# A decoder layer on one core: an output projection half a step sooner, its norm spread over three half steps, and an up product that trades places with two transposes

## The chip, the cores and the metric

The kernel runs on one core of a Trainium2 chip. The metric is the device time of one execution in microseconds, the median of several runs. The core's engines are PE (TensorE: matrix products and transposes), DVE (VectorE), ACT (ScalarE), POOL (GpSimd) and SP (SyncE, which here only issues DMAs). They run side by side, each through its own queue in order, and wait for one another on semaphores.

## What is computed

One decoder layer with the norm behind each part, for `x` of (2, 256, 128): 2 batches, 256 rows, width 128. Cut to what matters:

```python
x = layernorm(x + self_attention(x))          # 16 heads of width 8
x = layernorm(x + cross_attention(x, ctx))    # 512 keys, mask, 16 heads of width 8
x = layernorm(x + ffn(x))
# ffn: logits = x @ gate_w + gate_b; the 2 best of 8 experts, softmax over these two
#      out    = sum_e combine[:, e] * (gelu(x @ w1[e] + b1[e]) @ w2[e] + b2[e])
#      shared = gelu(x @ ws1 + bs1) @ ws2 + bs2;  ffn = out + shared
```

The change concerns the end of the cross attention of batch 0 (its output projection `@ wo`, the residual and the norm) and the place where batch 1's normed rows enter the feed-forward part.

## The kernel before, in words

**Cross attention** goes in 16 steps `r` (2 batches x 8 pairs of heads). Each step has two halves. In a half PE computes transposed scores (`scores_t`, 128 keys x 256 queries, lines 942 and 950) for ACT, which takes the exponential (line 695), and, two steps ahead, plain scores (`scores(r + 2, q)`, line 921) for DVE, which takes a row maximum over 512 keys (`row_max`, line 1315, two of them in a half). POOL negates and splits the maxima of a whole step (`neg_max`, lines 482 and 483), and PE turns them (line 799) as a further row of the transposed scores. `values` (line 965) multiplies the exponentials by the context's values into bank 6; ACT copies them (line 617), PE transposes them (`o0` to `o7`, line 983), and DVE divides by the sums (`take_out`, lines 1322 and 1324) into `att2` (in `region_x`).

**What sets the order.** It is written out by hand. Four dictionaries, `v_after_t0`, `v_after_t1`, `a_after_t0` and `a_after_t1`, say which further tile PE makes after the first (t0) or the second (t1) half of a step, for DVE (`v_`) or for ACT (`a_`). The same dictionaries build the lists `v_tiles` and `a_tiles`; a tile's number in its list gives its PSUM bank (three in rotation for DVE, four for ACT), and PE may start a tile only when the one three (or four) numbers back was read.

**Around the change.** `o3` completes the attention of batch 0, in the second half of step 10. `att2_t0` (line 783) transposes it, ACT copies it with a bias (line 710), `wo0` (line 792) is the output projection, and DVE adds the residual into `res` (`add_residual`, line 1282) and takes the norm's moments (`norm`, lines 1250, 1258, and `vare`, line 1261). POOL raises `vare` to the power −0.5 (`inv_sqrt`, line 458), and DVE scales the rows (`norm_end`, line 1268, two instructions, into `x2` in `region_n`). `x2_t0` turns them, in step 13. POOL also subtracts the high part of the feed-forward weights from the weights (`weights_low`, line 474, 1.28 us each) between its small instructions; `chunks` says in which step.

**Feed forward.** For each expert: up products (`up`, line 1090), ACT's gelu (line 600), a split into a high and a low part (line 610 on ACT or 1466 on DVE, and 1476 on DVE), down products (`down`, line 1114), and sums on DVE. PE runs `down(s)`, then perhaps a turned tile (`between`, helper `turn_other`), then `up(s + 4)`. For batch 1, `wo1` (line 792), its norm (`norm_end(4, ...)`) and the transposes `x2_t1` (line 783) come in this part; later `comb_t1` (line 1147) turns the experts' weights of batch 1, which DVE has computed (`router_weights`, up to line 1365).

Of the kernel before, what the change touches and what calls it, by code (L numbers as in the profile page):

```python
# [10 lines left out]
ALU = mybir.AluOpType  # L11
# [59 lines left out]
def decoder_layer(nc, x_t_w, x_tok, ctx_w, cols, rows, b2_rows, mask, w1, w2, heads, weights, out):  # L71
    with ExitStack() as ctx:
        def sb(name, shape, dt=F32):
            return ctx.enter_context(nc.sbuf_tensor(name, shape, dt))

        def sem(name):
            return ctx.enter_context(nc.semaphore(name))

        def views(region, *shapes):

            out, at = [], 0
            for shape in shapes:
                n = 1
                for k in shape:
                    n *= k
                v = region[:, at:at + n]
                names = "abcd"[:len(shape)]
                if len(shape) > 1:
                    v = v.rearrange(f"p ({' '.join(names)}) -> p {' '.join(names)}", **dict(zip(names, shape)))
                out.append(v)  # L90
                at += n
            assert at <= region.shape[1]
            return out
# [41 lines left out]
        res = sb("res", [P, NT, P])  # L135
# [4 lines left out]
        x1 = sb("x1", [P, NT, P])  # L140
# [20 lines left out]
        x2, x2_t = views(region_n, (NT, P), (B, S))  # L161
# [53 lines left out]
        x1_ready, x1_half, x2_ready = sem("x1_ready"), sem("x1_half"), sem("x2_ready")  # L215
# [5 lines left out]
        v_full, v_free = sem("v_full"), sem("v_free")  # L221
# [15 lines left out]

        v_after_t0 = {4: "qx8", 6: "qx10", 8: "qx12", 10: "qx14", 12: "wo0", 14: "gate0"}  # L240
        v_after_t1 = {0: "out_w1", 2: "q1"}
        for i in range(STEPS - 2):
            v_after_t1[2 * i + 4] = f"o{i}"
        v_after_t1[LAST - 1] = f"o{STEPS - 2}"
        a_after_t0 = {0: "att_t1", 1: "qx4", 2: "x1_t1", 3: "qx6"}
        a_after_t1 = {11: "att2_t0", 13: "x2_t0"}
        v_tiles = [("S", r, q, s) for r in range(2) for q in range(QT) for s in range(2)]
        a_tiles = ["qm0"]
        for r in range(LAST):
# [14 lines left out]
        v_no = {what: k for k, what in enumerate(v_tiles)}  # L264
# [22 lines left out]
        SECOND = 2 * FIRST  # L287
        THIRD = SECOND + HC * (EX - FIRST)
# [8 lines left out]
        def gelus(s):  # L297
            return sum(3 - groups[g][2] for g, hc in steps[:s + 1])
# [459 lines left out]
        def _(pe):  # L758
# [317 lines left out]
            def up(s):  # L1076
                g, hc = steps[s]
                o, b, n = groups[g]
                if s >= 4:
                    pe.wait_ge(gelu_done, gelus(s - 4))  # L1080
                if s < THIRD:
                    pe.wait_ge(wl_ready, 2 * o + 1)
                if s in (0, SECOND):
                    pe.wait_ge(x2l_ready, s // SECOND + 1)

                for i in range(3 - n):
                    w = slice((hc + i) * P, (hc + i + 1) * P)
                    cols = slice(i * n * S, (i + 1) * n * S)
                    for k, (lhs, rhs) in enumerate(((w_high, x2h), (w_high, x2l), (w_low, x2h))):
                        mm = pe.matmul(bank[s % 4][:, cols], lhs[2 * o][:, w],  # L1090
                                       rhs[:, b:b + n, :].rearrange("p b n -> p (b n)"), start=(k == 0), stop=(k == 2))
                mm.then_inc(up_ready, 1)
# [27 lines left out]
            def turn_last():  # L1120

                for q in range(QT):
                    pe.wait_ge(acc_done, len(groups) + q)
                    pe.transpose(bank[q][:, 0:P], acc[:, 1, q * P:(q + 1) * P], ident).then_inc(fin_full, 1)
# [46 lines left out]
            mm.then_inc(comb0_full, 1)  # L1171
            up(3)
            turn_other("att2_t1")
            between = {0: "wo1", 2: "x2_t1", 4: "gate1", SECOND + 1: "comb_t1", THIRD + 3: "fin0"}
            for s in range(TOTAL):
                if steps[s][0] == 2 and s == last_step[1] + 1:
                    pe.wait_ge(comb0_free, 1)
                down(s)
                if s in between:
                    turn_other(between[s])  # L1180
                if s + AHEAD < TOTAL:
                    up(s + AHEAD)
            turn_last()
        @block.vector
        def _(dve):
            chain = [0]

            def link(ins):

                chain[0] += 1  # L1190
                ins.then_inc(v_chain, 1)
                dve.wait_ge(v_chain, chain[0])
# [54 lines left out]
            def norm(b, src):  # L1247

                for q in range(QT):
                    dve.bn_stats(stats[:, 2 * b + q, :], src[:, q, :]).then_inc(v_chain, 1)  # L1250
                chain[0] += 2
                dve.wait_ge(v_chain, chain[0])
                norm_moments(b)
# [10 lines left out]
            def norm_end(k, b, dst, done, src):  # L1264
                dve.wait_ge(rstd_ready, k)
                for q in range(QT):
                    t = 2 * b + q
                    ins = dve.tensor_scalar(dst[:, t, :], src[:, q, :], mv[:, t, 0:1], rstd[:, t:t + 1],
                                            ALU.subtract, ALU.mult)
                    if q == 0:  # L1270
                        ins.then_inc(v_chain, 1)
                        chain[0] += 1
                ins.then_inc(done, 1)

            def of_batch(tile, b):
                return tile[:, 2 * b:2 * b + 2, :]

            def in_tiles(psum):
                return psum[:, 0:S].rearrange("p (q n) -> p q n", q=QT)

            def add_residual(b, psum, base, free, count):
                dve.tensor_tensor(of_batch(res, b), in_tiles(psum), base, ALU.add).then_inc(free, 1)
                dve.wait_ge(free, count)
                norm(b, of_batch(res, b))
# [65 lines left out]
            def router_end(b):  # L1350
                two = slice(2 * b, 2 * b + 2)
                dve.wait_ge(e2_ready, b + 1)
                link(dve.tensor_scalar(den[:, two], e2[:, two], 1.0, None, ALU.add))
                link(dve.reciprocal(gw[:, two, 0], den[:, two]))
                link(dve.tensor_tensor(gw[:, two, 1], e2[:, two], gw[:, two, 0], ALU.mult))
# [13 lines left out]
            def take_tile(what):  # L1369
                psum, count = v_bank(what), v_no[what] + 1  # L1370
                dve.wait_ge(v_full, count)
                if what.startswith("qx"):
                    a = int(what[2:]) % PAIRS
                    dve.tensor_copy(qx_t[:, a:a + 2, :].rearrange("p a q -> p (a q)"), psum[:, :]).then_inc(v_free, 1)
                elif what == "out_w1":
                    dve.wait_ge(xtok_ready, 1)
                    add_residual(1, psum, xtok[:, :, :], v_free, count)
                elif what == "q1":
                    dve.tensor_tensor(qf[:, 0, :].rearrange("p (q n) -> p q n", q=QT), in_tiles(psum),
                                      rw("bq").unsqueeze(1).broadcast_to([P, QT, P]), ALU.add).then_inc(v_free, 1)  # L1380
                elif what == "wo0":
                    dve.wait_ge(base_ready, 1)
                    add_residual(0, psum, of_batch(x1, 0), v_free, count)
                elif what == "gate0":
                    dve.wait_ge(a_free, a_no["x2_t0"] + 1)
                    router(0, psum, v_free, count)
                    x2_low(0)
                else:
                    if what == f"o{STEPS - 2}":
                        dve.wait_ge(v_free, v_no[f"o{STEPS - 3}"] + 1)  # L1390
                    take_out(int(what[1:]), psum, v_free)
# [5 lines left out]
            for r in range(LAST):  # L1397
                if r + 2 < LAST:
                    row_max(r + 2, 0)
                if r in v_after_t0:  # L1400
                    take_tile(v_after_t0[r])
                if r + 2 < LAST:
                    row_max(r + 2, 1)
                if r == 12:
                    norm_end(3, 0, x2, x2_ready, of_batch(res, 0))
                if r == LAST - 1:
                    dve.wait_ge(v_full, v_no[f"o{STEPS - 4}"] + 1)
                    dve.wait_ge(pv_ready, STEPS - 1)
                    dve.tensor_copy(ot[:, 0, :], bank[6][:, 0:S]).then_inc(pv_taken, 1)
                if r in v_after_t1:  # L1410
                    take_tile(v_after_t1[r])
            router_end(0)
            router_weights(0)

# [159 lines left out]
```

## Time and profile before

| | before |
|---|---|
| median of 3 runs | 146.7 us (146.56 to 147.13) |
| the profiled execution | 147.16 us, its span 145.4 us |
| PE busy | 133.4 us (92%) |
| DVE busy | 111.3 us (77%) |
| ACT busy | 109.5 us (75%) |
| POOL busy | 60.0 us (41%) |
| granted TensorE clock, mean | 0.992 |

The span goes from the first to the last instruction; the 1.8 us beside it belong to the execution but not to the engines' records. In the timeline a line gives start, duration, engine, line, operation, what it writes and reads, and in brackets the idle time of the engine before it with what ended that idle time. Consecutive instructions of an engine overlap a little, so the distance of two starts is a better price than one's duration. The chain of waits is the chain of work that ended last, in which each piece is followed back to what released it.

### The profile page before, as it was taken

How to read it: one execution, taken by the hardware profiler on the slowest of the kernel's cores; microseconds unless marked ns; L12 is line 12 of the kernel's file. 1: busy time of each engine (PE TensorE's matmuls, PEld its weight loads, DVE VectorE, ACT ScalarE, POOL GpSimd, SP SyncE). 2: the span in 40 equal slices, each digit the busy share in tenths (PEclk: the TensorE clock that was granted, in tenths of full speed). 3: DMA queues.
4: the chain of work that ended last, by engine and by line, in shares of the span. 5: the costliest groups of instructions: out<-in, count | busy, mean ns of one | idle time of the engine just before them, and what ended most of it. 6: DMA issues, size and time to landing. Idle time of an engine off the chain costs nothing.

```text
span 145.4 us, 3445 instructions
## 1 busy us (share of the span) xinstructions
PE 133.4 (92%) x1112; PEld 85.3 (59%) x1114; DVE 111.3 (77%) x328; ACT 109.5 (75%) x218; POOL 60.0 (41%) x107
## 2 busy tenths in 40 slices
PE   7997978879999999999979999899999999999940
PEld 6774544434333333333424369899788888899920
DVE  6283679897698888888897174979988878878883
ACT  0516776897778878887869997997898898999800
POOL 8555861165858958694985720201000000000031
PEclk9999999999999999999999999999999999999996
DMA  3970345926401353524332000340025000000002
GB/s 93 247 287 0 123 116 141 292 72 125 103 12 67 86 143 90 149 77 135 87 109 77 2 0 5 107 187 0 0 87 208 0 0 0 5 0 2 2 0 72
DMA packets 10339, 12.02 MB, mean 83 GB/s; under 512 B 2817, under 2 KB 6610, under 8 KB 10322
## 3 DMA queue, kind: packets, MB, share of 16 engines
q1 hardware_dynamic: 9458, 11.73, 27.3%
q10 hardware_dynamic: 864, 0.08, 0.4%
q8 instruction: 9, 0.15, 0.4%
q14 instruction: 8, 0.07, 0.1%
HBM read 10.48 MB, written 1.06 MB: 79 GB/s over the span
## 4 chain that ended last, share of the span: by engine, by line
PE 78%; DVE 7%; issue 6%; POOL 3%; ACT 2%; POOLq 1%; DVEq 0%; ACTq 0%
PE bank L1090 17%; PE bank L1114 15%; PE bank L965 11%; PE bank L942 6%; PE bank L950 6%; PE bank L921 4%; PE bank L799 3%; DVE region_j L1315 3%; PE bank L792 2%; PE bank L805 2%; PE bank L783 2%; PE bank L775 2%; PE bank L983 1%; POOL rstd L458 1%; PE bank L855 1%
## 5 line engine op out<-in xcount | busy, mean ns | idle before, releaser
L1315 DVE CUSTOM_DVE_ANT_0 region_j<-bank,mbias 128x512 bf16<-128x512 f32 x64 | 41.5, 688 | 8.0 <-PE bank L921 7.3
L695 ACT ACTIVATE region_p<-bank 128x512 f32<-128x512 f32 x64 | 34.8, 597 | 7.6 <-PE bank L950 7.0
L1090 PE MATMUL bank<-x_parts,split 128*128 128x256 f32 (+1 forms) x156 | 31.7, 329 | 0.0
L1114 PE MATMUL bank<-h_parts,split 128*128 128x256 f32 (+1 forms) x156 | 30.7, 325 | 0.0
L458 POOL TENSOR_TENSOR rstd<-vare,row 128x2 f32<-128x2 f32 x6 | 5.0, 830 | 51.2 <-DVE vare L1261 51.1
L1090 PEld LDWEIGHTS bank<-x_parts,split 128*128 128x128 f32 x156 | 23.7, 189 | 3.2 <-issue 0.8
L1114 PEld LDWEIGHTS bank<-h_parts,split 128*128 128x128 f32 x156 | 23.7, 190 | 2.5
L474 POOL TENSOR_TENSOR split<-raw,split 128x512 fp32r<-128x512 f32 x18 | 22.9, 1276 | 1.0 <-ACT split L583 0.7
L965 PE MATMUL bank<-region_p,vx 128*16 128x256 f32 x256 | 19.2, 383 | 0.4 <-ACT region_x L617 0.2
L600 ACT ACTIVATE region_m<-bank,col 128x256 f32<-128x256 f32 (+1 forms) x26 | 13.5, 555 | 3.5 <-PE bank L1090 3.4
L1476 DVE TENSOR_TENSOR h_parts<-region_p,h_parts 128x512 fp32r<-128x512 f32 x18 | 12.3, 690 | 4.2 <-ACT h_parts L610 4.0
L1476 DVE TENSOR_TENSOR h_parts<-region_m,h_parts 128x512 fp32r<-128x512 f32 x18 | 12.3, 689 | 2.9 <-ACT h_parts L610 2.3
L921 PE MATMUL bank<-kx,qx_t 64*128 64x512 bf16 x64 | 12.3, 378 | 1.9 <-DVE rowmax L1315 1.6
L600 ACT ACTIVATE region_p<-bank,col 128x256 f32<-128x256 f32 (+1 forms) x26 | 13.5, 552 | 0.7 <-PE bank L1090 0.5
L942 PE MATMUL bank<-mbias_t,ident_b 64*64 64x512 bf16 x64 | 12.9, 399 | 0.4 <-ACT region_p L695 0.2
L942 PE MATMUL bank<-region_m,ident_b 64*64 64x512 bf16 x64 | 12.9, 400 | 0.0
L950 PE MATMUL bank<-qm_t,kx 64*128 64x256 bf16 x128 | 12.5, 274 | 0.0
L610 ACT ACTIVATE h_parts<-region_p 128x512 fp32r<-128x512 f32 x18 | 11.4, 632 | 0.8
L482 POOL CAST qx<-rowmax 128x4 bf16<-128x4 f32 x16 | 3.3, 204 | 16.8 <-DVE rowmax L1315 16.5
L799 PEld LDWEIGHTS bank<-ident_b,qx 128*128 128x128 bf16 x64 | 3.7, 97 | 8.6 <-POOL qx L483 4.0
L965 PEld LDWEIGHTS bank<-region_p,vx 128*16 128x16 f32 x256 | 4.7, 94 | 6.5 <-issue 3.7
L942 PEld LDWEIGHTS bank<-mbias_t,ident_b 64*64 64x64 bf16 x64 | 3.5, 103 | 8.5 <-ACT region_p L695 6.2
(176 smaller groups left out, 202.7 us busy)
## 6 DMA issues: line engine op xcount, KB each, us to landing
raw<-w SPq DMA_DIRECT2D x18, 256.0 KB, 2.8
region_p<-weights SPq DMA_DIRECT2D x8, 256.0 KB, 3.6
heads<-region_p SPq DMA_DIRECT2D x2, 384.0 KB, 2.7
kx<-heads SPq DMA_DIRECT2D x12, 64.0 KB
region_p<-ctx_w SPq DMA_DIRECT2D x1, 640.0 KB, 6.0
kx<-heads SPq DMA_DIRECT2D x12, 48.0 KB
region_m<-mask SPq DMA_DIRECT2D x1, 512.0 KB, 6.7
region_x<-x_t_w SPq DMA_DIRECT2D x1, 256.0 KB, 2.7
```

The lines of the kernel that those rows point to most:

```text
L474: pool.tensor_tensor(w_low[m], raw_of(m), w_high[m].bitcast(F32), ALU.subtract).then_inc(wl_ready, 1)
L600: act.activation(hs(s)[:, k * w:(k + 1) * w], bank[s % 4][:, k * w:(k + 1) * w], ACT.Gelu, bias=col[:, at_:at_ + 1]).then_inc(gelu_done, 1)
L610: act.activation(h_high[:, s % SLOTS, :], hs(s), ACT.Copy).then_inc(high_by_a, 1)
L695: act.activation(pt[:, (2 * r + s) % (2 * GH), 512 * j:512 * j + 512], a_bank(("T", r, j, s))[:, :], ACT.Exp, scale=HEAD_SCALE).then_inc(a ...
L921: pe.matmul(v_bank(("S", r, q, s))[:, :], qx_t[half, a, q * P:(q + 1) * P], kx[half, b, a, :], start=True, stop=True).then_inc(v_full, 1)
L942: pe.matmul(a_bank(("T", r, j, s))[keys_k, :], ident_b[rows_k, rows_k], (mbias_s if s else mbias_t)[rows_k, 2 * j:2 * j + 2, :].rearrange( ...
L950: mm = pe.matmul(a_bank(("T", r, j, s))[:, k * S:(k + 1) * S], kx[half, b, a, keys:keys + P], qm_t[half, r % 2, :], start=False, stop=(k = ...
L965: mm = pe.matmul(bank[6][32 * g:32 * g + VROWS, 0:S], vx[:, b * KT + k, GH * a + g, :], pt[:, (GH * i + g) % (2 * GH), k * S:(k + 1) * S], ...
L1090: mm = pe.matmul(bank[s % 4][:, cols], lhs[2 * o][:, w], rhs[:, b:b + n, :].rearrange("p b n -> p (b n)"), start=(k == 0), stop=(k == 2))
L1114: mm = pe.matmul(down_bank(g)[:, 0:width], lhs[2 * o + 1][:, (hc + i) * P:(hc + i + 1) * P], rhs[:, s % SLOTS, i * width:(i + 1) * width], ...
L1315: dve.tensor_tensor_reduce(junk[:, n % 4, :], v_bank(("S", r, q, s))[:, :], mbias[:, q, :], 1.0, LOWEST, ALU.add, ALU.max, rowmax[:, 2 * b ...
L1476: dve.tensor_tensor(h_low[:, s % SLOTS, :], hs(s), h_high[:, s % SLOTS, :].bitcast(F32), ALU.subtract).then_inc(low_ready, 1)
```

## The change

`att2_t0` moves from the second to the first half of step 11, `wo0` from the first half of step 12 to the second half of step 11. On DVE the residual addition stands alone in step 11; the moments follow between the two halves of step 12's maxima (they stood there before too, with the addition in front); the scaling `norm_end` comes at the end of step 12, behind the division of `o4`, where it was in front of it. In the feed-forward part PE's `x2_t1` comes after `up(6)` instead of before it. Nothing is computed in another way.

```diff
-        v_after_t0 = {4: "qx8", 6: "qx10", 8: "qx12", 10: "qx14", 12: "wo0", 14: "gate0"}
-        v_after_t1 = {0: "out_w1", 2: "q1"}
+        v_after_t0 = {4: "qx8", 6: "qx10", 8: "qx12", 10: "qx14", 14: "gate0"}
+        v_after_t1 = {0: "out_w1", 2: "q1", 11: "wo0"}
...
-        a_after_t0 = {0: "att_t1", 1: "qx4", 2: "x1_t1", 3: "qx6"}
-        a_after_t1 = {11: "att2_t0", 13: "x2_t0"}
+        a_after_t0 = {0: "att_t1", 1: "qx4", 2: "x1_t1", 3: "qx6", 11: "att2_t0"}
+        a_after_t1 = {13: "x2_t0"}
...
-            between = {0: "wo1", 2: "x2_t1", 4: "gate1", SECOND + 1: "comb_t1", THIRD + 3: "fin0"}
+            between = {0: "wo1", 4: "gate1", SECOND + 1: "comb_t1", THIRD + 3: "fin0"}
...
                 if s + AHEAD < TOTAL:
                     up(s + AHEAD)
+                if s == 2:
+                    turn_other("x2_t1")
...
                 elif what == "wo0":
                     dve.wait_ge(base_ready, 1)
-                    add_residual(0, psum, of_batch(x1, 0), v_free, count)
+                    dve.tensor_tensor(of_batch(res, 0), in_tiles(psum), of_batch(x1, 0), ALU.add).then_inc(v_free, 1)
...
+                if r == 12:
+                    dve.wait_ge(v_free, v_no["wo0"] + 1)
+                    norm(0, of_batch(res, 0))
                 if r + 2 < LAST:
                     row_max(r + 2, 1)
-                if r == 12:
-                    norm_end(3, 0, x2, x2_ready, of_batch(res, 0))
...
                 if r in v_after_t1:
                     take_tile(v_after_t1[r])
+                if r == 12:
+                    norm_end(3, 0, x2, x2_ready, of_batch(res, 0))
```

On PE, from the first half of step 11: before, the transposes of `att2` (line 783, reading `region_x`) follow the second scores of the step:

```order
L921 MATMUL bank<-kx,qx_t 128x512 x2
L965 MATMUL bank<-region_p,vx 16x256 x4
L799 MATMUL bank<-ident_b,qx 128x128 x2
L942 MATMUL bank<-mbias_t,ident_b 64x512 x2
L942 MATMUL bank<-region_m,ident_b 64x512 x2
L950 MATMUL bank<-qm_t,kx 128x256 x4
L921 MATMUL bank<-kx,qx_t 128x512 x2
L783 MATMUL bank<-col,region_x 128x128 x2
```

Now they follow the first ones, and the projection (line 792) stands where they stood:

```order
L921 MATMUL bank<-kx,qx_t 128x512 x2
L783 MATMUL bank<-col,region_x 128x128 x2
L965 MATMUL bank<-region_p,vx 16x256 x4
L799 MATMUL bank<-ident_b,qx 128x128 x2
L942 MATMUL bank<-mbias_t,ident_b 64x512 x2
L942 MATMUL bank<-region_m,ident_b 64x512 x2
L950 MATMUL bank<-qm_t,kx 128x256 x4
L921 MATMUL bank<-kx,qx_t 128x512 x2
L792 MATMUL bank<-col,region_t 128x128 x2
```

So the second scores of step 13 have two more transposes ahead of them, and the first scores of step 14 the projection. On DVE, in step 12, before, from the residual addition on (one row maximum is two rows of line 1315):

```order
L1282 TENSOR_TENSOR res<-bank,x 128x256
L1250 BN_STATS stats<-res 128x6 x2
L1258 BN_AGGR mv<-stats 128x2 x2
L1261 TENSOR_SCALAR vare<-mv 128x2
L1315 ISA region_j,rowmax<-bank,mbias 128x512
L1315 ISA rowmax 128x1
L1315 ISA region_j,rowmax<-bank,mbias 128x512
L1315 ISA rowmax 128x1
L1268 TENSOR_SCALAR region_n<-res,mv,rstd 128x128 x2
L1322 RECIPROCAL orec<-bank 128x8
L1324 TENSOR_TENSOR region_x<-bank,orec 128x2x32
```

And now (the lines' numbers are 2 higher), from the end of the first two maxima on, the addition having gone ahead of these:

```order
L1317 ISA rowmax 128x1
L1252 BN_STATS stats<-res 128x6 x2
L1260 BN_AGGR mv<-stats 128x2 x2
L1263 TENSOR_SCALAR vare<-mv 128x2
L1317 ISA region_j,rowmax<-bank,mbias 128x512
L1317 ISA rowmax 128x1
L1317 ISA region_j,rowmax<-bank,mbias 128x512
L1317 ISA rowmax 128x1
L1324 RECIPROCAL orec<-bank 128x8
L1326 TENSOR_TENSOR region_x<-bank,orec 128x2x32
L1270 TENSOR_SCALAR region_n<-res,mv,rstd 128x128 x2
```

The moments keep their place between the maxima, and the scaling is the last thing before the maxima of step 15. On PE in the feed-forward part, the trade (line 783 is `x2_t1`, line 1090 `up(6)`):

```order
 L1090 MATMUL bank<-x_parts,split 128x256 x6
 L1114 MATMUL bank<-h_parts,split 128x256 x6
+L1090 MATMUL bank<-x_parts,split 128x256 x6
 L783 MATMUL bank<-col,region_n 128x128 x2
-L1090 MATMUL bank<-x_parts,split 128x256 x6
 L1114 MATMUL bank<-h_parts,split 128x256 x6
```

The product that stood behind the transposes now stands ahead of them.

## Rows read from the trace of the kernel before

**Rows 1.** The page, the chain that ended last: share of the span by engine

```profile
PE 78%; DVE 7%; issue 6%; POOL 3%; ACT 2%; POOLq 1%; DVEq 0%; ACTq 0%
```

**Rows 2.** Timeline of PE, steps 11 to 13: start, us, engine, line, what

```profile
66.01 0.62 PE L965 MATMUL bank<-region_p,vx 128*16 128x256 f32 x8
...
67.36 0.38 PE L921 MATMUL bank<-kx,qx_t 64*128 64x512 bf16 x2
...
74.23 0.39 PE L921 MATMUL bank<-kx,qx_t 64*128 64x512 bf16 x2 [0.80 <-DVE rowmax L1315]
...
75.89 0.38 PE L921 MATMUL bank<-kx,qx_t 64*128 64x512 bf16 x2
```

**Rows 3.** The chain in order of time: a projection, a pair of transposes

```profile
35.05 0.64 PE bank L792 x4
...
67.73 0.37 PE bank L783 x2
```

**Rows 4.** Timeline of DVE, steps 10 to 13

```profile
65.70 0.23 DVE L1324 TENSOR_TENSOR region_x<-bank,orec 128x64 f32<-128x64 f32 x1
...
67.77 0.69 DVE L1315 CUSTOM_DVE_ANT_0 region_j<-bank,mbias 128x512 bf16<-128x512 f32 x1 [0.36 <-PE bank L921]
...
69.58 0.69 DVE L1315 CUSTOM_DVE_ANT_0 region_j<-bank,mbias 128x512 bf16<-128x512 f32 x1 [0.50 <-PE bank L921]
...
71.26 0.49 DVE L1250 BATCH_NORM_STATS2 stats<-res 128x6 f32<-128x128 f32 x2
...
72.06 0.81 DVE L1261 TENSOR_SCALAR vare<-mv 128x2 f32<-128x2 f32 x1
72.78 0.68 DVE L1315 CUSTOM_DVE_ANT_0 region_j<-bank,mbias 128x512 bf16<-128x512 f32 x1
...
74.00 0.59 DVE L1268 TENSOR_SCALAR region_n<-res,mv,rstd 128x128 f32<-128x128 f32 x2
...
74.89 0.68 DVE L1315 CUSTOM_DVE_ANT_0 region_j<-bank,mbias 128x512 bf16<-128x512 f32 x1
```

**Rows 5.** Timeline of POOL, steps 11 to 13

```profile
69.14 0.20 POOL L482 CAST qx<-rowmax 128x4 bf16<-128x4 f32 x1 [1.76 <-DVE rowmax L1315]
...
71.57 1.28 POOL L474 TENSOR_TENSOR split<-raw,split 128x512 fp32r<-128x512 f32 x1
...
74.15 0.26 POOL L482 CAST qx<-rowmax 128x4 bf16<-128x4 f32 x1 [0.49 <-DVE rowmax L1315]
...
74.64 1.28 POOL L474 TENSOR_TENSOR split<-raw,split 128x512 fp32r<-128x512 f32 x1
```

**Rows 6.** Line 1261 by itself: min, median and max in ns

```profile
L1261 DVE TENSOR_SCALAR vare<-mv x6: 168/169/808, 14.1 to 141.3; 128x2 f32<-128x2 f32 x6
```

**Rows 7.** Timeline of DVE, the self attention

```profile
16.22 0.18 DVE L1230 TENSOR_SCALAR region_n<-region_n 128x32 f32<-128x32 f32 x1
```

**Rows 8.** Timeline of POOL, the self attention

```profile
15.19 1.93 POOL L449 TENSOR_SCALAR mbias<-region_m 128x512 bf16<-128x512 int32 x1
```

**Rows 9.** The chain in order of time, the feed-forward part: start, us, what

```profile
93.45 0.35 DVE region_n L1268
...
93.94 0.41 PE bank L783 x2
94.35 0.71 PE bank L1090 x6
...
104.61 0.22 PE bank L1147 x2
```

**Rows 10.** Timeline of DVE, the feed-forward part

```profile
97.06 0.69 DVE L1476 TENSOR_TENSOR h_parts<-region_p,h_parts 128x512 fp32r<-128x512 f32 x1 [0.80 <-ACT h_parts L610]
...
104.04 0.18 DVE L1365 TENSOR_TENSOR comb<-comb,hot 128x16 f32<-128x16 f32 x1
```

**Rows 11.** Timeline of ACT, the feed-forward part

```profile
94.67 0.38 ACT L588 ACTIVATE x_parts<-bank 128x256 fp32r<-128x256 f32 x1
...
95.97 0.64 ACT L610 ACTIVATE h_parts<-region_p 128x512 fp32r<-128x512 f32 x1
```

## The prediction

> **What bounds it now.** I read the page first: PE (TensorE) does most of the chain that ended last, DVE (VectorE) 7% of it [rows 1]. So only time in which PE stands still, or is given other work, can move the end; I looked in PE's timeline for gaps beside the moved instructions. There are two.
>
> The first is in step 13. PE would have started the scores of step 15 at 74.23 − 0.80 = 73.43, but stood 0.80 us until DVE's row maxima of step 14 freed the banks [rows 2]. DVE was late because before those maxima it added the residual and took the norm's statistics. The last of these, `vare` over two columns, took 0.81 us where the median of the six is 0.169 [rows 4, 6]. It began at 72.06 and ended at 72.87; POOL's weight subtraction ran from 71.57 to 72.85 [rows 5]. Four fifths of that instruction was thus a wait that ended with POOL's. The row maximum behind it began at 72.78.
>
> The second gap is in the feed-forward part. The second rows' transposes waited for DVE's last scaling (`region_n`), which ended at 93.45 + 0.35 = 93.80, and started at 93.94; they took 0.41, and only then came an up product of 0.71 [rows 9]. The chain passes from PE to DVE at 93.45: from there PE had nothing to do. In a running stream two such transposes take 0.22 [rows 9].
>
> The span is 145.4 us, the profiled execution 147.16 and the median of the runs 146.7. I work out differences on the trace and add them to both: 147.16 + d for its own execution, 146.7 + d for the median.
>
> **Part one: projection and transposes half a step sooner.** No instruction is added or taken away; all count, in new places. I write S15 for the scores of step 15.
>
> PE, step 11: the two `att2` transposes now follow the first half's scores of step 13, where PE went on with values at 66.01 [rows 2]. They read what DVE finishes at 65.70 + 0.23 = 65.93 [rows 4]. From DVE's end to a PE start I count 0.14 (93.80 to 93.94) [rows 9], so they start at 66.07: a new wait of 0.06. They take 0.37 [rows 3]. PE's second scores of step 13 move from 67.36 to 67.36 + 0.37 + 0.06 = 67.79 [rows 2]. DVE was waiting for just these (idle 0.36 before 67.77) [rows 4], so its maxima of 13 end 0.43 later too. What is queued behind them on DVE is now the residual addition, and POOL's negated maxima wait for them: POOL's chain that began at 69.14 moves by the same 0.43, and its subtraction from 71.57 to 72.00, ending at 73.28 [rows 5].
>
> ScalarE's copy of the transposes goes in front of its copy of the turned maxima. I price it at nothing: PE turns the maxima only after `values` of this half, 0.6 us later (66.01 0.62) [rows 2], and a like copy takes 0.38 [rows 11]. Without that cover the 0.38 would come on top.
>
> DVE, step 12: the projection's 0.64 [rows 3] now stands before S14 on PE, so DVE's first maxima of 14 move from 69.58 to 69.58 + 0.64 + 0.06 = 70.28 [rows 4]. The addition lies in DVE's old idle time before them. Two maxima take 74.00 − 72.78 = 1.22, so the statistics start at 71.50; in the old trace `vare` started 72.06 − 71.26 = 0.80 after their start [rows 4], now at 72.30. That is again inside POOL's subtraction (72.00 to 73.28). If it again waits for its end, the second maxima of 14 start at 72.78 + 0.43 = 73.21 and S15 at 74.23 + 0.43 = 74.66. **So the stall is not removed; it becomes 0.80 + 0.37 = 1.17 us, and PE is 0.43 late.** The addition was taken off a stretch whose end POOL sets; and the transposes, once behind S13, now hold DVE and POOL back.
>
> Bounds of this part: below, with a `vare` of 0.17 the maxima start by 72.30 + 0.17 = 72.47, and S15 comes 1.45 later (74.23 − 72.78), at 73.92: −0.31. Above, +0.43 and ScalarE's 0.38 = +0.81. I take +0.43, by the row that is this very instruction under this very overlap.
>
> The rotation of banks: S14 now waits for the last maxima of 13. These end at 67.77 + 0.43 + 1.22 = 69.42, and those of 14 start 0.86 later: no cost. DVE's output division of step 12 now goes before the scaling pair; POOL's power has the time of the maxima of 14. The transposes that use the scaled rows come after PE's scores at 75.89 [rows 2], 1 us behind the pair's end (before 74.89) [rows 4]. I price that at nothing, but see the second rival.
>
> The Trainium skill (SBUF — State Buffer, section "SBUF: two separate sides") says that VectorE and GpSimd share a port pair under an exclusive lock for a whole instruction, the loser waiting it out. Where `vare` ends with POOL's instruction, the trace agrees. By that rule the first part is +0.43; by an unhindered 0.17 us it is −0.31.
>
> **Part two: an up product before the second rows' transposes.** PE runs it at 93.45, done at 94.16; the transposes, ready at 93.94, then run in 0.22 and end at 94.38. Before, both were done at 93.94 + 0.41 + 0.71 = 95.06. PE gains **0.68**. The transposed rows reach ScalarE as before (94.38 against 94.35), so nobody's input is later, and the activation behind them no longer waits for the up product.
>
> How much lasts? The next thing PE needs from a late DVE is the turned weights of the experts, at 104.61 [rows 9]. DVE's combined weights end at 104.04 + 0.18 = 104.22 [rows 10], at the end of a back-to-back run that begins at 97.06. With 0.14 to PE they are ready at 104.36; PE now comes at 104.61 − 0.68 = 103.93. What starts DVE's run is ScalarE's high part, ended at 95.97 + 0.64 = 96.61 [rows 11], with 0.45 us that I can't explain before DVE starts. ScalarE's second copy of the turned rows ran from 94.67 to 95.05 [rows 11], and the up product ended at 95.06. Neighbours on an engine overlap by about 0.1 (`vare` ends 0.09 after its successor begins) [rows 4], so without the up product to wait for, ScalarE comes 0.1 sooner, and DVE with it. Then PE waits 104.36 − 0.10 − 103.93 = 0.33, and 0.68 − 0.33 = 0.35 is left. Were the unexplained 0.45 to vanish, all 0.68 would be. I take 0.35, as the gap is in the trace, and keep 0.68. The lower end is 0.
>
> **Sum:** +0.43 − 0.35 = +0.08 us: 147.2 for an execution like the profiled one, **146.8** for the median. About 0.5% (0.73 us, so 146.0 and 147.4) is what a measurement of this kernel can tell from no change.
>
> **Rivals.**
>
> *`vare` isn't held up (22%).* Then −0.31 − 0.35 = −0.66, or −0.99 with all of 0.68: 146.0 to 145.7. For it: at 16.22 a DVE TENSOR_SCALAR took 0.18 in the midst of a POOL instruction that ran 1.93 from 15.19 [rows 7, 8]; so not every such pair collides, and a schedule 0.3 us off would put `vare` before the subtraction. Against: the two ends agree within 0.02 us in the only case of this shape.
>
> *The scaling pair is held up (16%), the other side.* T is the end of the maxima of 14 (74.00 before). The pair stood at T, beside no more of POOL than one small cast of 0.26 [rows 5]. It now follows the output division: 74.89 − 74.00 = 0.89 for both [rows 4]. The pair's 0.59 overlaps what follows by about 0.07, so it is 0.52 of this and the division 0.37: the pair starts at T + 0.37, its second half at T + 0.63. POOL's next subtraction starts at T + 0.64 and lasts as long as the one before, 1.28 [rows 5]. If the second half loses, it waits until T + 1.92; the first maxima of 15 start 1.0 late, at T + 1.9, the first of them ends at T + 2.5, and PE's second scores of 15, at T + 1.89 before [rows 2], wait until T + 2.66: 0.77 more, hence 146.8 + 0.77 = 147.6. It decides as soon as the subtraction is ahead by 0.01 us. Against: the first half comes 0.2 us before it, and POOL's small cast beside the pair took 0.26 against 0.20 elsewhere [rows 5], so POOL was the one that gave way.
> The skill's page named above has whichever starts first keep the port pair, so by it this rival turns on which starts first.
>
> *The trade on PE does nothing (5%)*: if the scaling came later than 94.16, the wait would only move behind the up product. It is ready 0.20 before. Then +0.43: 147.1.
>
> **Chances.** Forecast 57%, its own range 146.4 (−0.25 with all of 0.68, and less 0.1 for small errors) to 147.1. Faster by over 0.5%: 13 of the first rival's 22, and 5 for sizes I misjudged, 18%. Slower by over 0.5%: 10 of the second's 16, 6 for ScalarE's 0.38 and others, 16%. Within: 66%. The range takes in both main rivals' centres: 145.9 to 147.6.
>
> **What would show it.** After: an idle PE of about 1.1 to 1.2 us before S15; `vare` again about 0.8 to 1.0 us, ending with a POOL subtraction; the scaling pair 0.6; no PE gap before the second rows' transposes; about 0.3 before the turned weights (line 1147 of the kernel before). Wrong, if `vare` is 0.17 and the first stall under 0.5, or if one scaling lasts over 1 us.

## The result and the profile after

The changed kernel is slower: 148.2 us against 147.0 us for the kernel before (medians of 19 runs each), ratio 1.007 with a 95% interval of 1.0048 to 1.0092, that is 0.7 to 1.35 us. The forecast was 146.8 us; the time lies outside its range of 145.9 to 147.6. Of the distance, 0.3 us is that the kernel before came to 147.0 here and to 146.7 in the three runs that the forecast started from; as a difference, the measured +1.0 stands against a forecast of +0.1 and the second rival's +0.9. The profiled execution of the changed kernel took 147.38 us (span 145.6).

PE's timeline of the changed kernel, from the place where the transposes now stand to the first scores that waited, and on to the second:

```profile
65.34 0.44 PE L783 MATMUL bank<-col,region_x 128*128 128x128 f32 x2
...
67.05 0.38 PE L921 MATMUL bank<-kx,qx_t 64*128 64x512 bf16 x2
...
73.85 0.39 PE L921 MATMUL bank<-kx,qx_t 64*128 64x512 bf16 x2 [1.10 <-DVE rowmax L1317]
...
76.32 0.39 PE L921 MATMUL bank<-kx,qx_t 64*128 64x512 bf16 x2 [0.64 <-DVE rowmax L1317]
```

The point in PE's queue that was at 66.01 [rows 2] is at 65.34 here: this execution's start, where nothing was changed, was 0.67 us shorter. So I measure from that point. S15 came 74.23 − 66.01 = 8.22 us after it, and now 73.85 − 65.34 = 8.51: **+0.29**. The second scores of 15 came 75.89 − 66.01 = 9.88 after it, and now 10.98: **+1.10**. The stall of 0.80 has become 1.10, and a second one of 0.64 stands behind it.

DVE in the same stretch, with the two instructions of the scaling pair one by one:

```profile
70.77 0.48 DVE L1252 BATCH_NORM_STATS2 stats<-res 128x6 f32<-128x128 f32 x2
71.29 0.25 DVE L1260 BATCH_NORM_AGGREGATE mv<-stats 128x2 f32<-128x6 f32 x2
71.57 0.93 DVE L1263 TENSOR_SCALAR vare<-mv 128x2 f32<-128x2 f32 x1
72.41 0.68 DVE L1317 CUSTOM_DVE_ANT_0 region_j<-bank,mbias 128x512 bf16<-128x512 f32 x1
...
73.63 0.20 DVE L1324 RECIPROCAL orec<-bank 128x8 f32<-128x8 f32 x1
73.86 0.22 DVE L1326 TENSOR_TENSOR region_x<-bank,orec 128x64 f32<-128x64 f32 x1
74.00 0.35 DVE L1270 TENSOR_SCALAR region_n<-res,mv,rstd 128x128 f32<-128x128 f32 x1
74.25 1.31 DVE L1270 TENSOR_SCALAR region_n<-res,mv,rstd 128x128 f32<-128x128 f32 x1
75.49 0.68 DVE L1317 CUSTOM_DVE_ANT_0 region_j<-bank,mbias 128x512 bf16<-128x512 f32 x1
```

And POOL:

```profile
71.20 1.28 POOL L474 TENSOR_TENSOR split<-raw,split 128x512 fp32r<-128x512 f32 x1
...
73.77 0.20 POOL L482 CAST qx<-rowmax 128x4 bf16<-128x4 f32 x1 [0.48 <-DVE rowmax L1317]
74.06 0.22 POOL L483 TENSOR_TENSOR qx<-rowmax,qx 128x4 bf16<-128x4 f32 x1
74.21 1.27 POOL L474 TENSOR_TENSOR split<-raw,split 128x512 fp32r<-128x512 f32 x1
```

Two DVE instructions end with a POOL subtraction. `vare` ends at 72.50, the subtraction at 72.48, as before [rows 4, 5]. The second scaling, which takes 0.34 or 0.35 when nothing of POOL's holds it, starts at 74.25 and ends at 75.56; POOL's subtraction started at 74.21, 0.04 before it, and ends at 75.48. The maxima of step 15 stand behind it.

The feed-forward part, from the chain that ended last (start, us, what), to be read against [rows 9]:

```profile
93.86 0.72 PE bank L1090 x6
...
94.80 0.71 PE bank L1114 x6
...
103.90 0.40 DVE comb L1365 x2
...
104.64 0.38 PE bank L1147 x2
105.02 0.70 PE bank L1090 x3
```

The gap before the second rows' transposes is gone. The down product behind them started at 94.35 + 0.71 = 95.06 before, 29.05 after the reference point, and now 29.46 after it: +0.41, where it was +1.10. So the trade gave 0.69. Then comes the wait for the turned weights: 0.30 in PE's timeline below. In the chain these transposes count 0.38, where they counted 0.22 before. Their own length is 0.38 in both timelines; but in the kernel before, where PE did not stand still, they began at 104.45 while the product ahead of them ran until 104.61. At the next up product the difference is 105.02 − 65.34 = 39.68 against 104.61 + 0.22 − 66.01 = 38.82: **+0.86**. From there on nothing more is gained or lost: from the start of that product (104.58 before, 104.78 now) to the end of the span it is 40.82 us in both. The mean granted clock, 0.992 before and 0.986 now, differs only behind 130 us (0.91 and 0.86 there, 1.00 up to it), so it plays no part. The turned weights, before and then now:

```profile
104.45 0.38 PE L1147 MATMUL bank<-col,comb 128*9 128x128 f32 x2
```

```profile
104.64 0.38 PE L1147 MATMUL bank<-col,comb 128*9 128x128 f32 x2 [0.30 <-DVE comb L1367]
```

### The profile page after: what moved, and what is told of

It reads as the page before. It is cut to its first block, busy times and chain, and to the rows that moved or that the text cites. A ratio compares the mean times of both kernels' runs of the same rounds, so it can differ in the third digit from the quotient of the medians.

```text
span 145.6 us, 3447 instructions
## 1 busy us (share of the span) xinstructions
PE 133.3 (92%) x1114; PEld 84.8 (58%) x1114; DVE 112.3 (77%) x328; ACT 109.6 (75%) x218; POOL 60.0 (41%) x107
## 4 chain that ended last, share of the span: by engine, by line
PE 72%; DVE 11%; issue 9%; POOL 3%; ACT 2%; POOLq 1%; DVEq 0%; ACTq 0%
PE bank L1090 15%; PE bank L1114 12%; PE bank L965 11%; PE bank L942 6%; PE bank L950 6%; PE bank L921 4%; PE bank L799 4%; DVE region_j L1317 4%; PE bank L792 3%; PE bank L805 2%; PE bank L783 2%; PE bank L775 2%; DVE h_parts L1481 2%; PE bank L983 1%; POOL rstd L458 1%
```

## Experiments

Theory A: a DVE instruction of the kind of `vare` or of the scaling is held up until the POOL subtraction that runs beside it has ended; the changed order put the scaling pair into the next one. Theory B: these instructions are slow through their place in DVE's queue, or PE's waits come from the new order of banks. Each kernel was timed in five rounds beside the kernel before on its chip; all ratios are to the kernel before.

**One: the scaling ahead of the division again.**

```diff
+                if r == 12:
+                    norm_end(3, 0, x2, x2_ready, of_batch(res, 0))
                 if r == LAST - 1:
...
                 if r in v_after_t1:
                     take_tile(v_after_t1[r])
-                if r == 12:
-                    norm_end(3, 0, x2, x2_ready, of_batch(res, 0))
```

> The changed kernel with only the scaling pair put back ahead of the division of o4. Theory A (the pair at its new place meets POOL's next weight subtraction and is held until that ends): the pair takes about 0.6 us again, PE's wait of 0.64 us before the second scores of step 15 is gone, the first stall stays about 1.1 us; about 0.8 us less than the changed kernel, ratio to before about 1.001. Theory B (the pair is slow for another reason, or PE waits there for a bank in the new rotation): the wait stays and the ratio stays near 1.007.

Measured: 0.9979 (0.9954 to 1.0004). The pair took 0.59 us, the second scores of 15 did not wait, the first stall stayed at 1.10. DVE and PE in that kernel:

```profile
73.82 0.59 DVE L1270 TENSOR_SCALAR region_n<-res,mv,rstd 128x128 f32<-128x128 f32 x2
```

```profile
74.04 0.39 PE L921 MATMUL bank<-kx,qx_t 64*128 64x512 bf16 x2 [1.10 <-DVE rowmax L1317]
...
75.71 0.38 PE L921 MATMUL bank<-kx,qx_t 64*128 64x512 bf16 x2
```

The ratio is a little below what theory A expected (1.001). By the ratios the reordering is worth 0.9%, 1.3 us; in the traces it is 0.83 us (the table below), about what the whole change costs, and the rest lies between the two series of runs. It rules out the banks as the cause of the second wait: their order is that of the changed kernel.

**Two: the order kept, POOL's subtraction taken from beside the pair.**

```diff
-                  11: (12, 13), 12: (14,), 13: (15,), 14: (16,), 15: (17,)}
+                  11: (12, 13), 13: (14, 15), 14: (16,), 15: (17,)}
```

> The changed kernel with its order on DVE and PE kept; only POOL's subtraction of weight part 14 is moved from step 12 behind the negated maxima of step 15. Theory A: no subtraction runs beside the pair, so the pair takes 0.6 us in its new place and the wait of 0.64 us is gone; ratio to before about 1.001. Theory B (the place behind the division is what costs): the pair stays at about 1.5 us and the ratio near 1.007. vare stays at 0.8 to 0.9 us by both, since the subtraction of part 13 is left alone.

Measured: 1.0029 (1.0003 to 1.0056). The pair took 0.59 us in its new place, `vare` 0.93, and the wait of 0.64 was gone. So the place in DVE's queue costs nothing; the POOL instruction beside it does. What I had not reckoned with is that the table also moves ScalarE's rounding of part 14, and PE then waited 0.63 us for its exponentials:

```profile
79.62 0.40 PE L942 MATMUL bank<-mbias_t,ident_b 64*64 64x512 bf16 x2 [0.63 <-ACT region_p L695]
```

**Three and four: the trade alone, and everything but the trade.**

```diff
-            between = {0: "wo1", 2: "x2_t1", 4: "gate1", SECOND + 1: "comb_t1", THIRD + 3: "fin0"}
+            between = {0: "wo1", 4: "gate1", SECOND + 1: "comb_t1", THIRD + 3: "fin0"}
...
+                if s == 2:
+                    turn_other("x2_t1")
```

> The kernel before with only the trade of the up product and the second rows' transposes. Forecast's part two: PE gains 0.7 us there and gives 0.3 to 0.5 back before the turned weights (line 1147 of before); net 0.25 to 0.35 us faster, ratio 0.998. Rival (the trade moves the wait only): ratio 1.000 and a gap of 0.5 us behind the up product.

> The changed kernel without the trade. By the trace of the changed kernel the attention part costs +1.1 us and the trade gives 0.25 back, so 0.25 us slower than the changed kernel: ratio to before about 1.008, with the gap of 0.5 us before the second rows' transposes back. If the trade costs something elsewhere, this is not slower than the changed kernel.

Measured: 0.9966 (0.9945 to 0.9986) with the trade alone, 1.0085 (1.0053 to 1.0117) without it in the changed kernel. With the trade alone the gain is clear, 0.5 us (0.2 to 0.8). In the changed kernel the ratios, 1.0085 and 1.0070, have intervals that overlap and don't show it by themselves; in the traces it is 0.23 us (the table below). In the trace of the third run the gap before the transposes is gone and 0.29 us stands before the turned weights; from S15 (74.43) to the up product behind these (104.52) it takes 30.09 us, where the kernel before took 104.58 − 74.23 = 30.35: 0.26 less. The starts are from PE's timeline:

```profile
74.43 0.39 PE L921 MATMUL bank<-kx,qx_t 64*128 64x512 bf16 x2 [0.80 <-DVE rowmax L1317]
...
104.39 0.38 PE L1147 MATMUL bank<-col,comb 128*9 128x128 f32 x2 [0.29 <-DVE comb L1367]
104.52 0.93 PE L1090 MATMUL bank<-x_parts,split 128*128 128x512 f32 x3
```

**Five and eleven: the kernel before, POOL's subtraction (and the rounding ahead of it) taken from beside `vare`.**

```diff
-                  11: (12, 13), 12: (14,), 13: (15,), 14: (16,), 15: (17,)}
+                  11: (12,), 12: (13, 14), 13: (15,), 14: (16,), 15: (17,)}
```

> The kernel before; only POOL's rounding and subtraction of weight part 13 are moved from step 11 to step 12 (the subtraction behind the negated maxima of step 14). Theory A (DVE's two-column addition vare is held until POOL's subtraction ends): vare takes 0.17 us instead of 0.81, PE's stall of 0.80 us before the scores of step 15 shrinks to 0.1 to 0.3 us, ratio to before 0.996. The scaling pair starts before the subtraction and stays at 0.6 us. Theory B (vare is slow at this place by itself): 0.81 us and 0.80 us stay, ratio 1.000.

> The kernel of the fifth run once more, for its time: its profile had PE's stall at 0.21 instead of 0.80 us (so 0.6 us less was due, ratio 0.996), its ratio was 0.9993 with an interval of 0.9965 to 1.0021. If the profile holds for the timed runs, both together give about 0.996 to 0.998; if not, 1.000 again.

In both profiles `vare` took 0.17 us and PE's stall was 0.21 instead of 0.80. Of the first:

```profile
71.88 0.17 DVE L1261 TENSOR_SCALAR vare<-mv 128x2 f32<-128x2 f32 x1
72.00 0.69 DVE L1315 CUSTOM_DVE_ANT_0 region_j<-bank,mbias 128x512 bf16<-128x512 f32 x1
```

```profile
73.46 0.39 PE L921 MATMUL bank<-kx,qx_t 64*128 64x512 bf16 x2 [0.21 <-DVE rowmax L1315]
```

The ratios were 0.9993 (0.9965 to 1.0021) and 0.9924 (0.9891 to 0.9958). The two intervals don't meet although the kernel is the same, so ratios from two series of runs are uncertain by some tenths of a percent more than their intervals say, and the first by itself misses the 0.996 that theory A expected. Their weighted mean, 0.9965, is close to what the trace promises (0.59 of 147, so 0.9960).

**Six: the same, with the trade.**

> As the run before, with the trade of the up product and the second rows' transposes too. Theory A: the two gains add, 0.5 and 0.26 us by the traces: ratio to before 0.994 to 0.995. If ratio and traces fall short of the sum, one gain is given back elsewhere.

Measured: 0.9951 (0.9919 to 0.9982), faster than the kernel before by its interval and by its trace (0.82 us, the table below); `vare` 0.17, S15's stall 0.22, the wait before the turned weights about 0.3. The two gains add, within what can be told.

**Seven: the kernel before, `vare` of this norm computed by POOL**, just ahead of its power. DVE has an empty instruction in its place, which signals POOL (not shown in the edit); nothing else moved.

```diff
+                if k == 3:
+                    link(pool.tensor_scalar(vare[:, t0:t0 + 2], mv[:, t0:t0 + 2, 1], LN_EPS, None, ALU.add))
                 pool.tensor_tensor(rstd[:, t0:t0 + 2], vare[:, t0:t0 + 2], rw("minus_half")[:, 0:2], ALU.pow)\
```

> The kernel before, with the addition vare of this one norm computed on POOL instead of DVE, just ahead of its power; POOL's order is otherwise kept, the subtraction of part 13 stays where it was. Theory A: DVE has no instruction that the subtraction holds up, so the maxima of step 14 start about 0.6 us sooner and PE's stall of 0.80 us falls to 0.1 to 0.3; part of it comes back, since the inverse deviation is ready about 0.3 us later and DVE's scaling waits for it. Ratio 0.996 to 1.000. Theory B (something at this place in DVE's queue costs 0.6 us whichever instruction stands there): the stall stays at 0.6 to 0.8 us.

Measured: 0.9995 (0.9968 to 1.0022). The subtraction ran where it had, and with no instruction of this kind on DVE the maxima of 14 followed at once and S15's stall was 0.21. But the scaling then waited 0.52 for the power, and the second scores of 15 waited 0.28:

```profile
72.71 0.69 DVE L1323 CUSTOM_DVE_ANT_0 region_j<-bank,mbias 128x512 bf16<-128x512 f32 x1 [0.15 <-DVE mv L1262]
...
74.54 0.60 DVE L1276 TENSOR_SCALAR region_n<-res,mv,rstd 128x128 f32<-128x128 f32 x2 [0.52 <-POOL rstd L460]
```

The row maxima run beside the subtraction unhindered; the gain of 0.6 is mostly given back.

This run also shows the opposite order of starts. The second scaling, then POOL's next subtraction:

```profile
74.80 0.34 DVE L1276 TENSOR_SCALAR region_n<-res,mv,rstd 128x128 f32<-128x128 f32 x1
```

```profile
74.91 1.36 POOL L476 TENSOR_TENSOR split<-raw,split 128x512 fp32r<-128x512 f32 x1
```

The scaling began 0.11 before the subtraction and was not held; the subtraction took 1.36 instead of 1.28.

**Eight: the changed kernel, POOL clear of both** (parts 13 and 14 behind the negated maxima of 15; ScalarE's order kept).

```diff
-                  11: (12, 13), 12: (14,), 13: (15,), 14: (16,), 15: (17,)}
+                  11: (12,), 13: (13, 14, 15), 14: (16,), 15: (17,)}
...
-                for m in chunks.get(r, ()):
+                for m in {12: (14,), 13: ()}.get(r, chunks.get(r, ())):
```

> The changed kernel with its order on DVE, PE and ScalarE; POOL's subtractions of parts 13 and 14 are moved behind the negated maxima of step 15, so that neither vare nor the scaling pair has one beside it. Theory A: vare 0.17, the pair 0.6, PE's first stall about 0.3 to 0.5 us in place of 1.10 and the second (0.64) gone; ratio to before 0.992 to 0.995. If the spread norm helps at all, it is here faster than the kernel before with the same subtraction moved (ratio about 0.994 to 0.995). Theory B: no change against the changed kernel, 1.007.

Measured: 1.0044 (1.0019 to 1.0069), a miss in the time. At the place itself theory A held: `vare` 0.17, S15's stall 0.40, the second gone; the pair took 0.89, for POOL was not clear of it after all. A rounding began 0.06 before the second scaling and held it, 0.64 instead of 0.35. DVE, then POOL:

```profile
73.69 0.64 DVE L1270 TENSOR_SCALAR region_n<-res,mv,rstd 128x128 f32<-128x128 f32 x1
```

```profile
73.63 0.62 POOL L469 CAST split<-raw 128x512 fp32r<-128x512 f32 x1
```

The price came later. ScalarE waited 1.59 us for a DMA into the weights' buffers, which are freed by the subtractions (late here), and PE later 0.91 for a copy of ScalarE's. ScalarE:

```profile
81.40 0.63 ACT L583 ACTIVATE split<-raw 128x512 fp32r<-128x512 f32 x1 [1.59 <-DMA raw<-w]
```

One of the late subtractions also fell beside another DVE instruction. DVE, then POOL:

```profile
84.56 1.11 DVE L1357 TENSOR_TENSOR gw<-e,gw 128x2 f32<-128x2 f32 x1
```

```profile
84.38 1.27 POOL L474 TENSOR_TENSOR split<-raw,split 128x512 fp32r<-128x512 f32 x1
```

A product of two columns, 0.16 us in the kernel before, lasted until 85.67; the subtraction ended at 85.65.

**Nine and ten: POOL's subtractions in two halves.**

```diff
-                pool.tensor_tensor(w_low[m], raw_of(m), w_high[m].bitcast(F32), ALU.subtract).then_inc(wl_ready, 1)
+                n = HID // 2
+                pool.tensor_tensor(w_low[m][:, 0:n], raw_of(m)[:, 0:n], w_high[m].bitcast(F32)[:, 0:n], ALU.subtract)\
+                    .then_inc(g_chain, 1)
+                chain[0] += 1
+                pool.tensor_tensor(w_low[m][:, n:], raw_of(m)[:, n:], w_high[m].bitcast(F32)[:, n:], ALU.subtract)\
+                    .then_inc(wl_ready, 1)
```

> The changed kernel with each of POOL's weight subtractions split into two instructions of 256 columns (about 0.7 us each instead of 1.28). Theory A1 (DVE gets the port when the POOL instruction that holds it ends): vare and the scaling pair wait for the end of one half only, vare at most 0.75 us and most likely near 0.4, the pair at most 1.2 instead of 1.56; PE's two stalls fall from 1.10 and 0.64 to about 0.5 and 0.2; ratio to before 1.000 to 1.003. Theory A2 (POOL keeps the port for all its queued work): vare 0.93 and the pair 1.5 stay, ratio 1.007.

> The kernel before with the trade and with POOL's subtractions split in two. A1: vare falls from 0.81 to about 0.2, PE's stall from 0.80 to 0.2 to 0.4 us, ratio to before about 0.995, like the run that moved one subtraction and made the trade. A2: the stall stays at 0.80, ratio 0.9965 as with the trade alone.

Measured: 1.0016 (0.9991 to 1.0040) for the changed kernel and 0.9975 (0.9950 to 1.0001) for the kernel before with the trade. A half took 0.73 us. In the changed kernel, DVE, then POOL:

```profile
72.83 0.51 DVE L1268 TENSOR_SCALAR vare<-mv 128x2 f32<-128x2 f32 x1
...
74.85 1.03 DVE L1275 TENSOR_SCALAR region_n<-res,mv,rstd 128x128 f32<-128x128 f32 x2
```

```profile
72.59 0.73 POOL L475 TENSOR_TENSOR split<-raw,split 128x256 fp32r<-128x256 f32 x1
73.28 0.73 POOL L478 TENSOR_TENSOR split<-raw,split 128x256 fp32r<-128x256 f32 x1
```

`vare` ended at 73.34, the first half at 73.32, and the second half was still to come: DVE waits for the instruction that runs, not for POOL's queue. PE's stall before S15 was 0.69, and the second was gone. With the kernel before, `vare` took 0.40 and the stall was 0.39. Both lost in another place, where PE waited for ScalarE before a step's values earlier on (0.39 and 0.68 us, against 0.17 in the kernel before), so the split is no free gain.

**The runs added up.** From the start of the first scores of step 13 (line 921) to the start of the up product behind the turned weights (line 1090) PE takes 104.58 − 65.69 = 38.89 us in the kernel before. The same in each profile, and the ratio turned into us of 147, the changed kernel first:

| run | first scores of 13 | that up product | against before | by the ratio |
|---|---|---|---|---|
| changed | 65.02 | 104.78 | +0.87 | +1.0 |
| one | 65.20 | 104.13 | +0.04 | −0.3 |
| two | 65.81 | 105.26 | +0.56 | +0.4 |
| three | 65.89 | 104.52 | −0.26 | −0.5 |
| four | 66.13 | 106.12 | +1.10 | +1.2 |
| five | 65.52 | 103.81 | −0.60 | −0.1 |
| eleven | 65.19 | 103.48 | −0.60 | −1.1 |
| six | 66.12 | 104.19 | −0.82 | −0.7 |
| seven | 66.22 | 104.97 | −0.14 | −0.1 |
| eight | 65.16 | 104.64 | +0.59 | +0.6 |
| nine | 66.28 | 105.08 | −0.09 | +0.2 |
| ten | 66.78 | 105.07 | −0.60 | −0.4 |

Nine and ten have 0.22 and 0.51 more ahead of this stretch. But for five and eleven, one kernel measured twice, trace and ratio agree within 0.35 us.

## Why the prediction was wrong

**What bounds it, and part one's stall:** right. The stall stayed, `vare` was again held until the subtraction's end. S15 was later by 0.29, forecast +0.43. Two terms were too large: the transposes did not wait 0.06 for DVE (second scores of 13: 67.05 − 65.34 = 1.71 against 67.36 − 66.01 = 1.35, +0.36), and POOL's subtraction came only 71.20 − 65.34 = 5.86 after the reference point, against 71.57 − 66.01 = 5.56: +0.30. Part of POOL's chain had been waiting for ScalarE and not for DVE. In the kernel before, the subtraction ahead of this one started at 69.66, behind a rounding of ScalarE's that ended at 68.94 + 0.64 = 69.58; in the changed kernel, where ScalarE's copy of the transposes had gone ahead, it started at 69.28, the rounding having ended at 68.91. ScalarE before, then now:

```profile
68.94 0.64 ACT L583 ACTIVATE split<-raw 128x512 fp32r<-128x512 f32 x1
```

```profile
68.28 0.63 ACT L583 ACTIVATE split<-raw 128x512 fp32r<-128x512 f32 x1
```

**The step that failed** is the one on the scaling pair: "I price that at nothing, but see the second rival". The pair was held up for 0.96 us, by the mechanism, at the place and at nearly the price of that rival: 0.81 on PE (1.10 − 0.29) where it said 0.77. With it the steps give +0.29 + 0.81 − 0.24 = +0.86, the rival's sum +0.43 + 0.77 − 0.35 = +0.85. I gave it 16%. The argument against it was that the pair's first half starts 0.2 us before the subtraction. But each of the two is held or not by itself, and the second started behind it. And I had the subtraction at T + 0.64 from a trace in which POOL's small cast beside the pair had itself been stretched to 0.26. With the pair moved away, that cast took 0.20 again, the subtraction started at 74.21 = T + 0.58 and the second scaling at 74.25 = T + 0.62. The forecast's own sentence, that it decides as soon as the subtraction is ahead by 0.01 us, fits this, and the stretched cast, which makes up most of the 0.06, stood in [rows 5]. Runs one, two and nine show the cause: take the pair away, take the subtraction away, or halve it, and the loss goes or shrinks. That the order of the starts decides is borne out on both sides: the second scaling was held with POOL's instruction ahead by 0.04 (changed kernel) and 0.06 us (run eight), and not held when it began 0.11 before it (run seven). The Trainium skill (SBUF — State Buffer, "SBUF: two separate sides") says that whichever of the two starts first has the port pair for its whole instruction. The 0.04 us and the held 0.96 agree with it. It also counts a DVE instruction with two inputs in SBUF, when GpSimd's instruction reads SBUF; the product of two columns of run eight agrees (1.11 instead of 0.16).

**Part two:** right in kind. PE gained 0.69 at the trade (forecast 0.68) and waited 0.30 before the turned weights (forecast 0.33). It kept 0.24, forecast 0.35, mainly since the transposes after that wait counted 0.38 and not 0.22: after a wait they have no product ahead of them to overlap with. The same difference stood in [rows 9] (0.41 against 0.22), and I used it for the gap that went but not for the one that came.

**The size:** 1.0 us measured (0.7 to 1.35) against 0.86 in the traces; the two agree within the interval. The first rival (`vare` free) did not occur here; runs five and six show what it is worth when made to.

What stays open: why the DVE instruction of [rows 7] was not held by POOL's of [rows 8], though it too is a TENSOR_SCALAR from SBUF to SBUF. No run here tests it, so that such a pair collides is shown for the instructions of this place and not as a rule. The subtraction of the changed kernel started at 74.21, while the first scaling ran until 74.35, and took no longer for it (1.27); the records don't show why that overlap cost nothing. Nor do I know what else the split of POOL's instruction moved earlier in the program.

## What to carry to other kernels

When an instruction is moved on one engine, look at what the other engine of a shared resource runs at its new place, for each instruction of a pair apart, and take that neighbour's start from a stretch without the collision that is being removed. An instruction of two columns can last nearly as long as its neighbour does. Where the margin between the two outcomes is below 0.1 us, neither is "likely": give both the chances of a coin, or order the work so that it doesn't hang on it (here: the scaling in front of the division as in the kernel before, one subtraction later, and the trade: 0.9951).

## What the runs showed of the hardware

A DVE TENSOR_SCALAR from SBUF to SBUF was held until the end of a POOL instruction that had started before it, in every case of this place: 0.81, 0.93, 1.31 us, 0.51 beside a half, 0.64 beside a rounding of 0.62, and 0.17 or 0.35 without. One that had started 0.11 us before POOL's was not held (0.34), and POOL's took 1.36 instead of 1.28. In the self attention one was not held either, though POOL's had started first (0.18) [rows 7, 8]. A TENSOR_TENSOR of two columns in SBUF was held to 1.11 us (0.16 in the kernel before). Row maxima that read PSUM and SBUF were not held. A POOL cast beside a scaling pair took 0.25 to 0.26 instead of 0.20. Two small PE transposes cost 0.38 to 0.41 after a wait and 0.22 in a running stream, where they began before the product ahead of them had ended; their own length was 0.38 there too.
